# First pair's statistics ahead of the gate values, and unused expert tiles spread between the experts

### What is the reference?

```
mod = (silu(c) @ wmod).reshape(16, 6, 1, 128)
sa, ca, ga, sb, cb, gb = mod[:, 0], ..., mod[:, 5]
ga, gb = sign(ga) * max(|ga|, 0.25), the same for gb
h = layernorm(x) * (1 + ca) + sa
x = x + ga * mamba2(h)              # in-projection, conv of 4 taps, silu, scan over time, gated norm, out-projection
h = layernorm(x) * (1 + cb) + sb
x = x + gb * moe(h)                 # top 2 of 8 experts, weights by softmax of the two logits
# expert e: (silu(h @ W1[e].T + b1[e]) * (h @ W2[e].T + b2[e])) @ W3[e].T + b3[e]
```

### Which lines change?

At the start, VectorE takes the moments and the shift of pair 0 before the gate values, with the constants between the two, and ScalarE normalises pair 0 before it copies the modulations. In the last list, each expert is moved up by its rank among the experts that have new tiles, at most by the number of unused places, so that unused places stand one by one between the first experts; should there be more than boundaries, the rest stay at the end. A list of which places are real (`real`) is kept, and an add waits for its direct predecessor only where it is the first tile of an expert and its predecessor is real (`need`).

```diff
--- before.py
+++ after.py
@@ -166,6 +166,12 @@
         mine = sb("mine", [P, LAST, E])
         tile_part = sb("tile_part", [P, LAST, E])
         tile_sum = sb("tile_sum", [P, LAST])
+        real = sb("real", [P, LAST])
+        need = sb("need", [P, LAST])
+        spare = sb("spare", [P, 1])
+        some = sb("some", [P, E])
+        rank = sb("rank", [P, E + 1])
+        seq_to = sb("seq_to", [P, E])
         seq_row = sb("seq_row", [P, NTILES])
         turn_of = sb("turn_of", [P, LAST], I32)
         tile_row = sb("tile_row", [P, NTILES], I32)
@@ -520,13 +526,14 @@
             act.wait_ge(consts_in, 16 * 3)
             nc.scalar.activation(exp_a[:, :], a_log, ACT.Exp).then_inc(s_act, 1)
             nc.scalar.activation(cs[:, :], ct[:, :], ACT.Silu).then_inc(s_cs, 1)
-            act.wait_ge(s_mod, 1)
-            for r in (SA, SB):
-                nc.scalar.activation(mod[:, r, :], FG[:, r * B:(r + 1) * B], ACT.Copy)
-            for r in (CA, CB):
-                last = nc.scalar.activation(mod[:, r, :], FG[:, r * B:(r + 1) * B], ACT.Copy, bias=1.0)
-            last.then_inc(s_modt, 1)
-            act.wait_ge(s_modt, 1)
+            def modulations():
+                act.wait_ge(s_mod, 1)
+                for r in (SA, SB):
+                    nc.scalar.activation(mod[:, r, :], FG[:, r * B:(r + 1) * B], ACT.Copy)
+                for r in (CA, CB):
+                    last = nc.scalar.activation(mod[:, r, :], FG[:, r * B:(r + 1) * B], ACT.Copy, bias=1.0)
+                last.then_inc(s_modt, 1)
+                act.wait_ge(s_modt, 1)
 
             def normalise(dst, src, rstd, shift):
                 for j in range(J):
@@ -664,6 +671,9 @@
                                                 gate_b[:, p % 2, k, :].unsqueeze(1).to_broadcast([P, C, D]), ACT.Copy)
                 last.then_inc(payload_ready, 1)
 
+            normalise1(0)
+            modulations()
+
             for i in range(-2, 13):
                 if is_tile(PT * i - 24):
                     expert_input(PT * i - 24)
@@ -705,7 +715,7 @@
                     conv_first(i + 1, 3)
                 if is_tile(PT * i - 20):
                     expert_input(PT * i - 20)
-                if is_pair(i + 2):
+                if 0 < i + 2 < NP:
                     normalise1(i + 2)
                 if is_tile(PT * i - 21):
                     expert_silu(PT * i - 21)
@@ -784,23 +794,25 @@
                 ins.then_inc(vec_step, 1)
                 vec.wait_ge(vec_step, count[0])
 
-            vec.wait_ge(consts_in, 16 * 3)
-            nc.vector.tensor_copy(before_r[:, :], before)
-            nc.vector.tensor_scalar(ones_r[:, :], upto, 0.0, 1.0, ALU.mult, ALU.add)
-            for k in range(2):
-                nc.vector.tensor_scalar(woutn[:, k, :], wout[:, k, :], norm_w[:, k:k + 1], None, ALU.mult)
-            vec.wait_ge(s_act, 1)
-            nc.vector.tensor_scalar(nega[:, :], exp_a[:, :], -1.0, None, ALU.mult).then_inc(const_ready, 1)
-            vec.wait_ge(gate_psum, 1)
-            nc.vector.tensor_scalar(gate_sign, FV[0:B, 0:2 * D], 0.0, 2.0, ALU.is_ge, ALU.mult).then_inc(gate_step, 1)
-            vec.wait_ge(gate_step, 1)
-            nc.vector.scalar_tensor_tensor(out=gate_raw, in0=gate_sign, scalar=-1.0, in1=FV[0:B, 0:2 * D],
-                                           op0=ALU.add, op1=ALU.mult).then_inc(gate_step, 1)
-            vec.wait_ge(gate_step, 2)
-            nc.vector.tensor_scalar(gate_size, gate_raw, 0.25, None, ALU.max).then_inc(gate_step, 1)
-            vec.wait_ge(gate_step, 3)
-            nc.vector.scalar_tensor_tensor(out=gate_all, in0=gate_sign, scalar=-1.0, in1=gate_size,
-                                           op0=ALU.add, op1=ALU.mult).then_inc(gate_step, 1)
+            def constants():
+                vec.wait_ge(consts_in, 16 * 3)
+                nc.vector.tensor_copy(before_r[:, :], before)
+                nc.vector.tensor_scalar(ones_r[:, :], upto, 0.0, 1.0, ALU.mult, ALU.add)
+                for k in range(2):
+                    nc.vector.tensor_scalar(woutn[:, k, :], wout[:, k, :], norm_w[:, k:k + 1], None, ALU.mult)
+                vec.wait_ge(s_act, 1)
+                nc.vector.tensor_scalar(nega[:, :], exp_a[:, :], -1.0, None, ALU.mult).then_inc(const_ready, 1)
+            def gate_values():
+                vec.wait_ge(gate_psum, 1)
+                nc.vector.tensor_scalar(gate_sign, FV[0:B, 0:2 * D], 0.0, 2.0, ALU.is_ge, ALU.mult).then_inc(gate_step, 1)
+                vec.wait_ge(gate_step, 1)
+                nc.vector.scalar_tensor_tensor(out=gate_raw, in0=gate_sign, scalar=-1.0, in1=FV[0:B, 0:2 * D],
+                                               op0=ALU.add, op1=ALU.mult).then_inc(gate_step, 1)
+                vec.wait_ge(gate_step, 2)
+                nc.vector.tensor_scalar(gate_size, gate_raw, 0.25, None, ALU.max).then_inc(gate_step, 1)
+                vec.wait_ge(gate_step, 3)
+                nc.vector.scalar_tensor_tensor(out=gate_all, in0=gate_sign, scalar=-1.0, in1=gate_size,
+                                               op0=ALU.add, op1=ALU.mult).then_inc(gate_step, 1)
 
             def moments(src, mean2, var, done):
                 for j in range(J):
@@ -989,6 +1001,16 @@
                     last = nc.vector.memset(buf[:, :], 0.0)
                 link(last)
 
+            def spread_spares():
+                nc.vector.tensor_scalar(spare[:, :], seq_from[:, E:E + 1], -1.0, float(NTILES), ALU.mult, ALU.add)
+                link(nc.vector.tensor_scalar(some[:, :], tiles_new[:, :], 0.5, None, ALU.is_ge))
+                link(nc.vector.tensor_tensor(out=seq_part[:, :, :], in0=part["lower"].rearrange("p (a b) -> p a b", a=E + 1),
+                                             in1=some[:, :].unsqueeze(1).to_broadcast([P, E + 1, E]), op=ALU.mult))
+                link(nc.vector.tensor_reduce(out=rank[:, :], in_=seq_part[:, :, :], axis=AX.X, op=ALU.add))
+                link(nc.vector.tensor_scalar(rank[:, :], rank[:, :], spare[:, :], None, ALU.min))
+                link(nc.vector.tensor_tensor(out=seq_from[:, 0:E], in0=seq_from[:, 0:E], in1=rank[:, 0:E], op=ALU.add))
+                link(nc.vector.tensor_tensor(out=seq_to[:, :], in0=seq_from[:, 0:E], in1=tiles_new[:, :], op=ALU.add))
+
             def list_tiles(first, n, newest):
                 span = slice(first, first + n)
                 link(nc.vector.tensor_tensor(out=tiles_new[:, :], in0=newest[:, :], in1=tiles_then[:, :], op=ALU.subtract))
@@ -997,14 +1019,24 @@
                 link(nc.vector.tensor_tensor(out=seq_part[:, :, :], in0=seq_part[:, :, :],
                                              in1=tiles_then[:, :].unsqueeze(1).to_broadcast([P, E + 1, E]), op=ALU.add))
                 link(nc.vector.tensor_reduce(out=seq_from[:, :], in_=seq_part[:, :, :], axis=AX.X, op=ALU.add))
+                if first + n == NTILES:
+                    spread_spares()
                 nc.vector.tensor_tensor(out=begun[:, 0:n, :], in0=seq_from[:, :].unsqueeze(1).to_broadcast([P, n, E + 1]),
                                         in1=wide(part["tile_no"][:, span], E + 1), op=ALU.is_le)
                 link(nc.vector.tensor_tensor(out=row_base[:, :], in0=tiles_then[:, :], in1=seq_from[:, 0:E], op=ALU.subtract))
                 link(nc.vector.scalar_tensor_tensor(out=row_base[:, :], in0=row_base[:, :], scalar=float(TR), in1=part["region"],
                                                     op0=ALU.mult, op1=ALU.add))
-                nc.vector.scalar_tensor_tensor(out=tile_part[:, 0:n, :], in0=wide(part["tile_no"][:, span], E), scalar=float(TR),
-                                               in1=row_base[:, :].unsqueeze(1).to_broadcast([P, n, E]), op0=ALU.mult, op1=ALU.add)
-                link(nc.vector.tensor_tensor(out=mine[:, 0:n, :], in0=begun[:, 0:n, 0:E], in1=begun[:, 0:n, 1:E + 1], op=ALU.subtract))
+                if first + n == NTILES:
+                    link(nc.vector.tensor_tensor(out=tile_part[:, 0:n, :], in0=seq_to[:, :].unsqueeze(1).to_broadcast([P, n, E]),
+                                                 in1=wide(part["tile_no"][:, span], E), op=ALU.is_le))
+                    link(nc.vector.tensor_tensor(out=mine[:, 0:n, :], in0=begun[:, 0:n, 0:E], in1=tile_part[:, 0:n, :], op=ALU.subtract))
+                    link(nc.vector.tensor_reduce(out=real[:, 0:n], in_=mine[:, 0:n, :], axis=AX.X, op=ALU.add))
+                    link(nc.vector.tensor_tensor(out=real[:, 0:n], in0=real[:, 0:n], in1=begun[:, 0:n, 0], op=ALU.subtract))
+                    link(nc.vector.tensor_scalar(real[:, 0:n], real[:, 0:n], 1.0, None, ALU.add))
+                else:
+                    nc.vector.tensor_tensor(out=mine[:, 0:n, :], in0=begun[:, 0:n, 0:E], in1=begun[:, 0:n, 1:E + 1], op=ALU.subtract)
+                link(nc.vector.scalar_tensor_tensor(out=tile_part[:, 0:n, :], in0=wide(part["tile_no"][:, span], E), scalar=float(TR),
```

(15 more changed lines are left out.)

### What did one profiled run look like?

How to read it: one execution, slowest core, us unless ns; L and a number is a source line. 1 busy time by engine, 2 the same in 40 slices (tenths; PEclk the granted TensorE clock), 3 DMA queues, 4 the chain that set the end, 5 groups by cost and what they waited for, 6 DMA issues and landing times. The chain is left out here.

```text
span 878.7 us, 13494 instructions
## 1 busy us (share of the span) xinstructions
PE 698.0 (79%) x3713; PEld 533.7 (61%) x3713; DVE 606.1 (69%) x1618; ACT 448.2 (51%) x967; POOL 544.6 (62%) x398
## 2 busy tenths in 40 slices
PE   1578888798698899979998998999957851966773
PEld 1347557567467677756876686768746641645552
DVE  2548969989987998999899979986654440312221
ACT  2564675675676677648666666466423210312120
POOL 1215315647647678877877787778686666355556
PEclk9889698699798999999999999899988885988787
DMA  6000001111114533752564146434736785657673
GB/s 182 8 1 1 0 25 37 49 49 61 49 55 128 148 82 92 180 121 60 131 175 120 32 115 163 120 78 100 199 81 154 195 206 119 149 111 156 132 152 32
DMA packets 81273, 88.85 MB, mean 101 GB/s; under 512 B 7360, under 2 KB 67696, under 8 KB 81200
## 3 DMA queue, kind: packets, MB, share of 16 engines
q1 hardware_dynamic: 54528, 61.37, 24.3%
q0 software_dynamic: 26672, 26.62, 16.9%
HBM read 54.50 MB, written 33.46 MB: 100 GB/s over the span
## 5 line engine op out<-in xcount | busy, mean ns | idle before, releaser
L456 POOL DMA_INDIRECT out<-xs x142 | 229.8, 1618 | 133.6 <-issue 57.8
L426 POOL DMA_INDIRECT rows<-payload,pos x128 | 134.4, 1050 | 47.1 <-issue 31.2
L868 DVE SCALAR_TENSOR_TENSOR xbc<-T,table,xbc 128x511 f32<-128x511 f32 (+2 forms) x192 | 141.7, 746 | 8.3 <-ACT xbc L605 3.7
L1085 DVE SCALAR_TENSOR_TENSOR xs<-FX,xs 128x128 f32<-128x128 f32 x142 | 43.0, 344 | 102.5 <-PE FX L1403 91.6
L647 ACT ACTIVATE sg<-FG,wt 128x256 f32<-128x256 f32 x142 | 59.4, 471 | 100.2 <-PE FG L1390 95.4
L1403 PE MATMUL FX<-wt,hid 128*128 128x128 f32 x568 | 90.4, 307 | 20.1 <-DVE hid L1077 19.6
L1390 PE MATMUL FG<-xt,wt 128*128 128x256 f32 x284 | 84.2, 424 | 15.9 <-DMA wt<-in_wt 15.3
L1077 DVE SCALAR_TENSOR_TENSOR hid<-FV,wt,sg 128x256 f32<-128x256 f32 x142 | 61.9, 477 | 48.1 <-ACT sg L647 30.0
L1403 PEld LDWEIGHTS FX<-wt,hid 128*128 128x128 f32 x568 | 76.0, 208 | 30.4 <-DVE hid L1077 22.4
L1390 PE MATMUL FV<-xt,wt 128*128 128x256 f32 x284 | 82.8, 419 | 10.6 <-DVE hid L1077 10.4
L654 ACT ACTIVATE xt<-FX 128x256 f32<-128x256 f32 x71 | 27.2, 384 | 123.7 <-PE FX L1380 110.9
(11 more groups left out here) (184 smaller groups left out, 1397.7 us busy)
## 6 DMA issues: line engine op xcount, KB each, us to landing
wt<-in_wt SPq DMA_DIRECT2D x71, 386.0 KB
xs<-rows SPq DMA_DIRECT2D x71, 258.0 KB
x<-in_x SPq DMA_DIRECT2D x8, 512.0 KB, 3.8
out<-x SPq DMA_DIRECT2D x8, 512.0 KB
out<-xs POOLq DMA_INDIRECT x142
rows<-pad SPq DMA_DIRECT2D x8, 258.0 KB
rows<-payload,pos POOLq DMA_INDIRECT x128
gate_a<-gates SPq DMA_DIRECT2D x8, 128.0 KB
```

Source lines behind the costliest of these rows:

```text
L426: pool.indirect_dma_start(d["rows"], bass.IndirectOffsetOnAxis(ap=pos[:, k, n:n + 1], axis=0), payload[:, n, :], None).then_inc(scattered, 16)
L456: pool.indirect_dma_start(d["out"], bass.IndirectOffsetOnAxis(ap=xs[:, t % XSR, c, PAY - 1:PAY].bitcast(U32), axis=0), xs[:, t % XSR, c, 0 ...
L868: last = nc.vector.scalar_tensor_tensor(out=xbc[:, t, k, tap:L], in0=T[:, k, 0:L - tap], scalar=w, in1=xbc[:, t, k, tap:L], op0=ALU.mult, ...
```

### How long did it take before?

| | us |
|---|---|
| median of 3 executions | 878.79 |
| profiled execution, own time | 880.45 |
| profiled execution, span | 878.7 |
| PE busy | 698.0 (79%) |
| DVE busy | 606.1 (69%) |
| POOL busy | 544.6 (62%) |
| ACT busy | 448.2 (51%) |
| PE busy from 560 to 640 us | 77.11 of 80 |
| PE busy from 774 to 842 us | 46.12 of 68 |
| adds to the output (L456), POOL busy | 229.8, x142 |
| the same, POOL idle before them | 133.6 |
| last constant landed, first VectorE work | 8.31 |
| last gate instruction on VectorE ends | 14.63 |
| last add issued (two a tile) | 872.77 |

### What was predicted before the run?

The prediction took a serial chain to bound the start and GpSimd's adds into the output to set the last list's pace, with TensorE close behind. 878.8 - 7 - 7 = 864.8; predicted 865.0 us, range 858 to 873.

### Faster or slower?

The kernel now needs 2.6% less time.

The kernel after took 858.26 us (median of 4 executions, 851.47 to 863.79) where the kernel before, on the same chip, took 879.58 us. The ratio is 0.974, 95% interval 0.970 to 0.979: faster by 18 to 27 us. The profiled execution took 851.47 us, the fastest of the four, with a span of 849.7 us.

A forecast was written before the change was run, and what follows sets the result against it.

The forecast's parts named there:

- two terms of 7 us: 7 us from the earlier start carried to the end, and 7 us kept from the adds of the last list.
- the discount of 5 to 8 us: Last list: TensorE, only 4 to 9 us ahead and stalling, will often be late; of 12 to 15 us, 7 kept.
- The start: Start chain: pair 0's turning on TensorE begins at about 15.2 us, 7.7 us earlier; 7 us carried to the end.
- What covering the waits of the adds saves by itself: Last list, GpSimd's adds: unused tiles at four of seven boundaries leave some 0.6 us wait each; 12 to 15 us saved.
- The longer list on VectorE: List building on VectorE: an estimated 3 us longer, ending long before the last rows are scattered, costing nothing.
- The rival, 882 us: Whole kernel: start's gain swallowed, TensorE's stalls move with last tiles, scatters 3 us later; slower given 0.03, within 0.5% 0.09.

### Why was the prediction right in its direction and wrong in its size?

The forecast was 865 us, 14 us less than before, from two terms of 7 us. Measured were 18 to 27 us less (ratio 0.974, interval 0.970 to 0.979, where the forecast made 0.984). The outcome has two causes. The larger is the last list: with the start left as it was and only the unused tiles spread, the kernel took 866.6 us for 880.8 (12 to 21 us less by its interval). The other is the reordered start, which alone gave 870.9 us (6 to 14 us less). The step that failed is the discount of 5 to 8 us that the forecast took off the list's gain because TensorE would be late: in the change it was nothing.

**The start, forecast 7.7 us on the chain and 7 at the end: right.** VectorE had stood idle until the last constant landed at 8.31 us and then worked the gates first. Put first, pair 0's moments began at 4.68 us, in that idle time, and TensorE's first turning moved from 22.94 to 14.79 us, 8.15 us. Nothing later took it back: with the start alone reordered the kernel was faster by 6 to 14 us, median 870.9 for 880.8.

**What covering the waits of the adds saves by itself, forecast 12 to 15 us: somewhat too high for the change.** From the first tile of the last experts (place 51) to the last add it took 97.0 us before and 87.5 and 86.2 us in two profiles of the change, so 9.5 and 10.8 us less; in the kernel with only the tiles spread 82.9 us, 14.2 less. Four of seven waits of 2.9 to 4.8 us got an unused tile in front, as forecast (beyond the 0.3 us of issue the seven averaged 3.8 us, not 3.9). But the forecast left 0.6 us of each, and the profile shows 1.4 to 2.0 us, at six places instead of four (0.9 to 1.9 us in the second profile): where the adds issue back to back, the add two places before has not landed when its follower is ready. Place 54 started 5.3 us after the second add of place 52 had been issued; before, place 53 started 4.3 us after it.

**TensorE as a limit that takes 5 to 8 of these 12 to 15 us, so that 7 are left: this step failed.** The forecast read TensorE's stalls in the last list, such as the 8.8 us before the result of place 57, as a sign that TensorE could hardly go faster, and its results as 4 to 9 us ahead of the adds. In the kernel before they came 3.8 to 16.6 us before their adds at places 51 to 66. The very result of that stall ended at 801.7 us, and its add started 7 us later:

```profile
808.76 1.55 POOL L456 DMA_INDIRECT out<-xs  x1 [4.81 <-DMA out<-xs]
```

The stalls went back to the adds themselves. SyncE's queue issues the loads of rows and weights in order, and a load of rows waits until the add seven places before has landed; the weights stand behind it. When the adds went faster, TensorE was fed sooner: its waits for weights from 754 us to the end fell from 15.3 us before, and 14.1 with only the start reordered, to 2.4 and 4.6 in two profiles of the change, and the last weights were issued at 819.28 us instead of 852.46. With that the results stayed ahead of the adds from place 51 on, by 2.2 us at the least in one profile (place 57: result at 776.90, add at 779.13) and 1.3 us in the other (place 59):

```profile
793.18 0.61 DVE L1119 SCALAR_TENSOR_TENSOR xs<-FX,xs 128x128 f32<-128x128 f32 x2 [2.59 <-PE FX L1441]
```

```profile
795.05 1.55 POOL L462 DMA_INDIRECT out<-xs  x1 [0.30 <-issue]
```

An add that waits for its result starts 0.79 us after it, so the discount that was due in the change is nothing, but the margin was only 0.5 to 1.4 us. In two other kernels it was used up. With the tiles spread and the start of before, where the adds landed sooner, the results of places 57, 59 and 61 were what came last, and cost 1.3 us at most. With the unused tiles in front of the last four experts the results came last at places 64 to 67 and 69. So the forecast was right that TensorE is near, and had the price wrong: nothing to 1.3 us with the tiles spread as in the change, where it took 5 to 8. With the measured 8 us of the start and the 10 us that the list gained in the two profiles of the change, or the 14 us of the kernel with only the tiles spread, the sum comes to 18 to 22 us, which reaches the measured interval. The two errors, of the covered waits and of the discount, were of opposite sign, and the discount was the larger.

**Which part of the change in the list does it: the missing wait more than the layout.** With the tiles spread, but the first tile of each expert still waiting for the unused tile before it, the kernel took 868.6 us, and the stretch from place 51 took 92.1 and 93.7 us in two profiles. Against 86.2 and 87.5 of the change that is about 6 us for the wait; against 97.0 and 95.8 of the two kernels with the unused tiles at the end, about 3.5 us for the layout. Both are differences of means of two profiles each, and the two of each pair differ by 1.2 to 1.5 us.

**Why the layout counts.** With the unused tiles early, the last two boundaries fall where no more rows and weights are on their way, and the wait for the landing is 2.5 to 2.7 us there, in all five profiles of kernels with the unused tiles in front of the second to fifth expert; at the boundaries of the kernel before it was 2.9 to 4.8 us. The wait goes with what SyncE's queue moved during it: nothing at those last two boundaries, 280 KB or more at every boundary of the kernels with the unused tiles at the end. Where the wait for the unused tile was kept, its first wait, at place 54, saw only some 140 KB of loads, and it too was short, 2.60 and 2.53 us. The Trainium skill, "DMA: Bandwidth & Descriptors", section "Latency and other measured facts", says the same in general: the fixed cost of a transfer is mostly the access to memory, and it is smaller under a lighter load of it. The trace agrees, 2.6 us against 4.3. The DMA share was 0.30 from 826 to 849 us of the kernel after and 0.73 from 719 to 828. With the unused tiles placed before the last four experts instead, the three uncovered boundaries waited 4.5 to 4.7 us, the stretch took 89.9 us, and the kernel 863.0 us for the change's 858.3. That experiment does not isolate the price of a landing, as its adds ended up waiting for TensorE (3.1 us at place 65). That a short wait and little loading go together is shown, not that the one causes the other; a kernel with the loads taken away and all else kept was not run.

**That the wait itself can't simply be dropped** follows from what the adds do: two experts' tiles can hold the same token. The Trainium skill, "DMA: Bandwidth & Descriptors", section "Rules for kernel authors", says that an accumulating transfer reads its destination and writes it later, so that beside another access to the same bytes it must wait for the earlier one's semaphore. No run here shows what comes of leaving such a wait out; the change only leaves it out where the tile before is unused and its adds go to spare rows.

**The longer list on VectorE, forecast 3 us and hidden: right.** Building the last list took 10.8 us for 7.1, 3.7 us more. It ends long before the first add of the last list (at 695 us, and place 49 was added at 739.4), and from the add of place 46 to that of 51 it took 37.3 us for 38.1.

**The rival, 882 us** by a start swallowed later and results late at the end, did not come: the start's gain stayed, and no delay by the longer list shows.

**What stays open.** The parts seen in the profiles, 8.2 us at the start and about 10 in the last list, make 18, the lower end of the measured 18 to 27. The times of the two halves tried alone, 9.9 and 14.3 us less, make 24. The stretch between the two, from the first turning to place 46, in which the change alters nothing but the list's arithmetic, took 702 to 717 us in eight profiles of six kernels: 712.9 before, 702.3 and 710.0 with the change, 717.4 with the start alone, 716.0 with the spreading alone, 714.5 and 711.5 with the wait kept, 714.8 with the late places. These lie in no order that fits an edit. They go rather, if loosely, with the mean granted clock of TensorE in that stretch: 0.93 of full speed in the shortest, 0.90 in the two longest, 0.91 to 0.92 in the others. The kernel before has 0.91 there, the same as the second profile of the change, and is 3 us longer. Whether these few us belong to the change could not be settled.

### What carries over to other kernels?

A stall of one engine in a loop through buffers is not a limit of its own until you have followed its loads back: if they wait for the very step that you make faster, the stall shrinks with it. How near a limit is, read from how long each result lies ready before it is used, not from how long its engine stood idle. Where a transfer must wait for another to land, put harmless work between the two, and put it where loads are heavy, since here the landing was cheapest where nothing else was loaded. Look at what the first engine of a serial start does while it waits for constants: data that came sooner can be worked on in that time.

### What did the runs show of the hardware?

An add into the output (two indirect DMAs of 128 rows) let a follower that had to wait for it start 2.9 to 4.8 us after its issue had ended in the kernel before, while rows and weights were being loaded, and 2.5 to 2.7 us after when nothing else was loaded. With the add of another tile issued in between, the follower started 4.6 to 5.7 us after it, in two profiles of the change. An add that had to wait for VectorE's result started 0.79 us after the result had ended. Executions of one and the same kernel differed by up to 12 us (851.5 to 863.8). The two profiles of the change are 849.7 and 856.4 us long, and the filled middle alone differs by more than that (702.3 and 710.0 us), so that one profile says little there about a change of 1%.
